# Two graph layers and a mixture of experts on one core: layer 1's source-by-node matrices are stored and read again in layer 2, and the sums of expert rows are made earlier

### What is the reference?

```
def _gcn_conv(x, src, dst, ew, W, b, n_nodes):
    xW = x @ W
    deg = segment_sum(ew, dst, n_nodes) + 1.0
    dinv = rsqrt(deg)
    norm = dinv[src] * ew * dinv[dst]
    agg = segment_sum(norm[:, None] * xW[src], dst, n_nodes)
    agg = agg + (dinv * dinv)[:, None] * xW
    return agg + b

h1 = relu(_gcn_conv(layernorm(x), src, dst, ew, W1, b1, n))
h2 = relu(_gcn_conv(h1, src, dst, ew, W2, b2, n))
x = x + h2
tokens = layernorm(x)
# each token to the 2 best of 8 experts, weights normalised
out = tokens
for e in range(8):
    h = gelu(tokens @ w1[e] + b1[e])
    out = out + combine[:, e:e + 1] * (h @ w2[e] + b2[e])
return x + out
```

### What was edited?

Layer 2 takes layer 1's division into slots (64 of three groups, 33 of four, one of one), and gathers 325 groups. Layer 1 stores each finished matrix to DRAM in pieces of up to four blocks, and VectorE waits for these stores before it clears the matrix for the next one. In layer 2, TensorE runs 196 steps beside the groups: 98 blocks with the first two ranges side by side (256 columns), then 98 with the third (128 columns); each step needs one load of 128 rows of the table and one of the stored matrix, with two buffers of each. The order of the blocks changes with it. Fetching of expert rows moves from 11 to 9 slots behind, their sum from 12 to 9 slots behind and to an earlier place in VectorE's slot, and the store of the output ahead of the expert tiles' stores in SyncE's slot.

```diff
-NG2 = NG
-PER2 = [R] * NI
+NG2 = NG1
+PER2 = PER
-ORDER2 = list(range(NB - 1, -1, -1))
+ORDER2 = [*range(NB - 1, NB - 1 - AT_SLOT, -1), *range(EARLY - 1, -1, -1), *range(NB - 1 - AT_SLOT, EARLY - 1, -1)]
-BEHIND, KEEP = 11, 16
+BEHIND, KEEP = 9, 16
+CHUNKS = -(-HB // BLOCKS)
+BLOCKS1 = PH * PIECES * HB
+PASSES = -(-PH // 2)
+STEPS2 = PASSES * NB
+STEP2_AT = [R + j * (CUM[AT_SLOT - 3] - 2 * R) // STEPS2 for j in range(STEPS2)]
+SUM2_AT = [STEP2_AT[(q + 1) * NB - 1] + 1 for q in range(PASSES)]
+    amat = nc.dram_tensor("amat", [PASSES, NB, P, 2 * DW], F32).ap()
...
+        def store_mat(j):
+            p, c, b = j // (PIECES * HB), j // HB % PIECES, j % HB
+            n = min(BLOCKS, HB - b)
+            if b == 0:
+                sp.wait_ge(s_mat, sum(place <= BLOCK_AT[j] for place in TILE_AT))
+            to = amat[p // 2, c * HB + b:c * HB + b + n, :, p % 2 * DW:(p % 2 + 1) * DW].rearrange("b p d -> p b d")
+            sp.dma_start(to, mat_nodes[:, b:b + n, :]).then_inc(s_matout, 16)
...
+                        if j % HB % BLOCKS == 0:
+                            store_mat(j)
...
+        def load_dense(j):
+            b, u, width = j % NB, j % 2, DW * parts_of(j // NB)
+            sp.wait_ge(s_block, BLOCKS1 + max(0, j - 1))
+            sp.dma_start(rows2[u], ytab[1][b * P:(b + 1) * P, :]).then_inc(s_rowsin[u], 16)
+            sp.dma_start(mats2[u][:, 0:width], amat[j // NB, b, :, 0:width]).then_inc(s_rowsin[u], 16)
...
-            if i > 1:
-                for n in range(TAT[i - 2], TAT[i - 1]):
-                    store_tile(n, i - 1)
-            if i > BEHIND + 1:
-                store_sum(i - BEHIND - 1)
+            if i > BEHIND:
+                store_sum(i - BEHIND)
+            tiles = range(TAT[i - 2], TAT[i - 1]) if i > 1 else []
+            steps = [j + 2 for j, n in enumerate(STEP2_AT) if CUM2[min(i, NI)] <= n < CUM2[min(i + 1, NI)] and j + 2 < STEPS2]
+            for n in range(max(len(tiles), len(steps))):
+                for j in steps[n:n + 1]:
+                    load_dense(j)
+                if n < len(tiles):
+                    store_tile(tiles[n], i - 1)
...
-                if n == CUM2[i] + 1 and i > BEHIND:
+                if n == min(CUM2[i] + 1, CUM2[i + 1] - 1) and i > BEHIND:
                     rows_of(i - BEHIND)
...
+        def dense2(j):
+            q, b, u = j // NB, j % NB, j % 2
+            width = DW * parts_of(q)
+            if b == 0:
+                wait(pe, s_dense, PH * PIECES + q if q else 0)
+            pe.wait_ge(s_rowsin[u], landed2(j))
+            for k in range(KD):
+                m = pe.matmul(psT[:, k * D:k * D + width], rows2[u][:, k * P:(k + 1) * P], mats2[u][:, 0:width],
+                              start=b == 0 and k == 0, stop=b == NB - 1 and k == KD - 1, skip_group_check=True)
+            m.then_inc(s_block, 1)
+
+        def step2(n):
+            group(1, n)
+            for j, at_n in enumerate(STEP2_AT):
+                if at_n == n:
+                    dense2(j)
...
             if n + 1 < PH * PIECES:
+                v.wait_ge(s_matout, MOUT + (n + 1) * CHUNKS * 16)
                 link(v.memset(mat, 0.0))
...
+        def dense_sums2(n):
+            v.wait_ge(s_block, BLOCKS1 + (n + 1) * NB)
+            for p in range(parts_of(n)):
+                column = words(v, tcol[0:1, 2 * n + p:2 * n + p + 1], 1, PAD, DUMMY)[0]
+                for k in range(KD):
+                    to = accT[:, k, bass.ds(column, DW)]
+                    then(v.scalar_tensor_tensor(to, psT[:, k * D + p * DW:k * D + (p + 1) * DW], is_plain[:, 0:1], to, ALU.mult, ALU.add))
+            v.sem_inc(s_dense, 1)
...
             turn2(0)
+            if i > BEHIND:
+                sum2(i - BEHIND)
             if s:
                 linear2(s)
...
             turn2(1)
-            if i > BEHIND + 1:
-                sum2(i - BEHIND - 1)
```

More of the change, by code:

```diff
@@ L121 @@
 TILE, TILE_AT, BLOCK_AT, SUM_AT = dense_places()
+CHUNKS = -(-HB // BLOCKS)
[4 more added lines that the diff above has]
+SUM2_AT = [STEP2_AT[(q + 1) * NB - 1] + 1 for q in range(PASSES)]
+assert SUM2_AT[-1] < CUM[AT_SLOT - 1]
 assert SUM_AT[-1] < CUM[AT_SLOT + 1]
@@ L290, in build @@
     x22 = new[:, 11 * D:12 * D]
+    rows2 = [new[:, (12 + u) * D:(13 + u) * D] for u in range(2)]
+    mats2 = [new[:, (14 + u) * D:(15 + u) * D] for u in range(2)]
     TOT, STARTS, RANK, BASE, CNT = (slice(8 * n, 8 * n + 8) for n in range(5))
@@ L394, in build @@
     s_square = sem("s_square")
-    s_gcol = sem("s_gcol")
+    s_gcol = sem("s_gcol_matout")
+    s_matout, MOUT = s_gcol, 16
     s_rwt = sem("s_rwt")
@@ L534, in wait, with parts_of, landed2 @@
             eng.wait_ge(s, count)
+    def parts_of(q):
+        return min(2, PH - 2 * q)
+    def landed2(j):
+        r = j % 2
+        return 16 * (len(range(r, BLOCKS1, TB)) + 2 * (j // 2 + 1))
     def uses(k):
@@ L657, in store_sum @@
             sp.dma_start(out[b * P:b * P + n, :], got[c % 2][1][0:n, :]).then_inc(m_out[c % 2], 16)
+        def load_dense(j):
[3 more added lines that the diff above has]
+            sp.dma_start(mats2[u][:, 0:width], amat[j // NB, b, :, 0:width]).then_inc(s_rowsin[u], 16)
+        sp.wait_ge(s_matout, MOUT + PH * PIECES * CHUNKS * 16)
         load_x(1)
+        for j in range(2):
+            load_dense(j)
         for i in range(1, NI + 2):
@@ L662, in _ @@
                 load_x(i + 1)
-            if i > 1:
-                for n in range(TAT[i - 2], TAT[i - 1]):
-                    store_tile(n, i - 1)
-            if i > BEHIND + 1:
-                store_sum(i - BEHIND - 1)
-        for c in range(NI + 1 - BEHIND, NI + 1):
+            if i > BEHIND:
[4 more added lines that the diff above has]
+                for j in steps[n:n + 1]:
+                    load_dense(j)
+                if n < len(tiles):
+                    store_tile(tiles[n], i - 1)
+        for c in range(NI + 2 - BEHIND, NI + 1):
             store_sum(c)
@@ L916, in _ @@
                 act.wait_ge(s_dense, PH * PIECES)
+                act.wait_ge(s_matout, MOUT + PH * PIECES * CHUNKS * 16)
                 act.dma_start(w1_s, ew1.rearrange("e (k p) n -> p e k n", p=P)).then_inc(s_experts, 16)
@@ L1370, in _ @@
             tiles = range(TAT[last - 1], TAT[last]) if last > 0 else []
-            if groups:
-                group(1, groups[0])
+            for n in groups[0:1]:
+                step2(n)
             if last > 0:
@@ L1376, in _ @@
                 lin2(s)
-            if groups:
-                group(1, groups[1])
+            for n in groups[1:2]:
+                step2(n)
             for j, n in enumerate(tiles[0:2]):
                 hidden2(n, j, last)
-            if groups:
-                group(1, groups[2])
+            for n in groups[2:3]:
+                step2(n)
             if s:
@@ L1391, in _ @@
             for n in groups[3:]:
-                group(1, n)
+                step2(n)
             for j, n in enumerate(tiles[2:]):
@@ L2025, in turn2 @@
                         selection(q + R)
+                    for n, at_n in enumerate(SUM2_AT):
+                        if NG1 + at_n == q:
+                            dense_sums2(n)
             turn2(0)
+            if i > BEHIND:
+                sum2(i - BEHIND)
             if s:
@@ L2046, in _ @@
                 counts2(s)
-        for c in range(NI - BEHIND, NI + 1):
+        for c in range(NI + 1 - BEHIND, NI + 1):
             sum2(c)
```

### What does the profiler show before the change?

The page is one execution under the profiler, slowest core; times in us unless marked ns, Lnnn a source line. Parts: engine busy times, 40 slices in busy tenths (PEclk is TensorE's granted clock), DMA queues, the critical chain, the costliest instruction groups (busy, mean ns, idle before and its releaser), DMA issues.

```text
span 4530.7 us, 70283 instructions
## 1 busy us (share of the span) xinstructions
PE 3653.3 (81%) x21363; PEld 3144.7 (69%) x21364; DVE 2483.3 (55%) x9841; ACT 837.1 (18%) x2926; POOL 2976.5 (66%) x3128
## 2 busy tenths in 40 slices
PE   7778788877878887778888878888888888888884
PEld 6467677766776776667767767777767777767773
DVE  6768568646557543246655554554555555555542
ACT  4301001000000000012222222222222222222221
POOL 3177767767677777767766666666666666666652
PEclk9889999989899997779877887777778777687776
DMA  6445555555564555334434443334344334343431
GB/s 144 116 135 152 176 154 150 167 158 171 158 178 121 162 165 151 111 105 128 126 115 115 121 119 110 113 115 116 114 116 121 110 115 119 111 120 116 115 107 62
DMA packets 355172, 586.62 MB, mean 129 GB/s; under 512 B 69474, under 2 KB 255573, under 8 KB 354792
## 3 DMA queue, kind: packets, MB, share of 16 engines
q0 software_dynamic: 147072, 401.80, 31.8%
q1 hardware_dynamic: 200542, 175.22, 12.3%
q10 hardware_dynamic: 7178, 5.02, 0.5%
HBM read 473.15 MB, written 108.62 MB: 128 GB/s over the span
## 4 chain that ended last, share of the span: by engine, by line
PE 37%; POOL 25%; DMA 15%; issue 13%; DVE 7%; ACT 2%; SPq 1%; DVEq 1%; POOLq 0%; ACTq 0%
POOL msg L724 21%; PE part L1209 12%; PE psY L1362 7%; DMA msg<-ytab,srcT 6%; PE psY L1360 4%; DMA old<-ytab 4%; DMA out<-new 4%; PE psY L1276 3%; POOL new L752 3%; PE psY L1268 2%; PE psD L1209 2%; PE psD L1351 2%; PE psG L1159 2%; DVE wbuf L1869 1%; DVE sel L1662 1%
## 5 line engine op out<-in xcount | busy, mean ns | idle before, releaser
L724 POOL DMA_INDIRECT msg<-ytab,srcT x2868 | 2738.2, 955 | 1052.6 <-issue 847.4
L1209 PE MATMUL part<-sel,msg 128*128 128x96 f32 x8880 | 1367.9, 319 | 436.5 <-DMA msg<-ytab,srcT 435.7
L1209 PEld LDWEIGHTS part<-sel,msg 128*128 128x128 f32 x8880 | 1311.8, 233 | 474.3 <-DMA msg<-ytab,srcT 434.8
L1662 DVE TENSOR_SCALAR sel<-iota,relT,ewT 128x96 f32<-128x96 f32 x2868 | 769.0, 342 | 2.0 <-ACT accbuf L835 1.2
L1671 DVE TENSOR_TENSOR accbuf<-accbuf,part 128x192 f32 x555 | 195.6, 352 | 975.9 <-PE part L1209 925.4
L752 POOL DMA_INDIRECT new<-ytile,gidx x196 | 188.4, 961 | 410.9 <-DMA out<-new 358.1
L1362 PE MATMUL psY<-wbuf,new 128*128 128x256 f32 x1080 | 396.9, 502 | 0.0
L1268 PE MATMUL psY<-wbuf 128*128 128x196 f32 x1072 | 290.5, 375 | 116.2 <-DVE wbuf L1869 78.5
L1209 PE MATMUL psD<-sel,msg 128*128 128x96 f32 x2592 | 333.7, 285 | 32.9 <-DMA msg<-ytab,srcT 32.8
L1209 PEld LDWEIGHTS psD<-sel,msg 128*128 128x128 f32 x2592 | 326.4, 203 | 39.2 <-DMA msg<-ytab,srcT 37.4
L1362 PEld LDWEIGHTS psY<-wbuf,new 128*128 128x128 f32 x1080 | 231.1, 237 | 147.2 <-issue 120.7
(11 more groups left out here) (282 smaller groups left out, 3683.3 us busy)
## 6 DMA issues: line engine op xcount, KB each, us to landing
msg<-ytab,srcT POOLq DMA_INDIRECT x2868
old<-ytab SPq DMA_DIRECT2D x294, 128.0 KB, 3.3
ytile<-new SPq DMA_DIRECT2D x270, 128.0 KB
ytile<-gb SPq DMA_DIRECT2D x66, 512.0 KB
ytab<-xS SPq DMA_DIRECT2D x99, 128.0 KB
ytab<-msg SPq DMA_DIRECT2D x98, 128.0 KB, 1.8
accbuf<-in_x SPq DMA_DIRECT2D x97, 128.0 KB, 3.0
xS<-in_x SPq DMA_DIRECT2D x97, 128.0 KB
```

Source lines behind the costliest of these rows:

```text
L724: pool.indirect_dma_start(msg[:, r * GT + j, :], None, ytab[q >= NG1], bass.IndirectOffsetOnAxis(ap=srcT[:, g * GT + j:g * GT + j + 1].bit ...
L1209: m = pe.matmul(slot[:, h * W:(h + 1) * W], msg[:, tile0 + j, h * P:(h + 1) * P], sel[:, sel0 + j, :], start=(j == 0), stop=(j == GT - 1))
L1662: t = v.tensor_scalar(sel[:, r * GT + j, :], iota[:, 0:W], relT[:, g * GT + j:g * GT + j + 1], ewT[:, g * GT + j:g * GT + j + 1], ALU.is_e ...
```

### How long did it take before?

| | before |
|---|---|
| time, median of 3 | 4563.05 us (4543.62 to 4564.27) |
| profiled execution, its own time | 4532.48 us, span 4530.7 us |
| mean granted TensorE clock | 0.834 |
| TensorE busy | 3653.3 us (81%) |
| GpSimd busy | 2976.5 us (66%) |
| VectorE busy | 2483.3 us (55%) |
| ScalarE busy | 837.1 us (18%) |
| DMA | 586.62 MB, mean 129 GB/s |

### Did it help?

Run time went down by 9.3%.

The changed kernel takes 4135.07 us (median of 4, 4128.43 to 4139.56) against 4561.34 us before: a ratio of 0.9072, 95% interval 0.9045 to 0.9098, so 9.3% faster.

A forecast was written before the change was run, and what follows sets the result against it. GpSimd was taken to pace layer 2, with TensorE and its dependences taking over after the change. Slots of 2224 us against 2646 save 420, about 10 back in the tail, perhaps 15 lost in layer 1: 4140 us, range 4000 to 4290.

The forecast's parts named there:

- GpSimd as the pacing engine: In layer 2 GpSimd's gathers, fetches, issue and waits make up 2435 of 2450 us; it waited for nothing else.
- The two savings as a sum: In layer 2, 338 us of gathers and most of about 340 us of output-store waits leave GpSimd: 680 us.
- TensorE's price and where it takes over: In layer 2, 171 us of groups leave TensorE, about 200 us of steps come; it takes over before 680 us are gained.
- The clock: TensorE's granted clock in layer 2 rises from 0.78 to 0.85 to 0.9, since the long gaps go.
- The lengths of slots: Layer 2's slots, 27 us now, become 22 us for 64 of three groups and 24 for 34 others: 420 us less.
- the tail: After layer 2's slots: about 10 us back.
- Layer 1: In layer 1, 19 MB of stores and waits for them before each clearing of the matrix cost perhaps 15 us.
- What could have made it slower: Step loads behind stores land late (196 waits of 3.3 us, 647 us), sums hold VectorE: 4600 us; chance of slower 0.04.

### Why was the prediction right, and where its steps missed?

**What made the kernel faster.** In layer 2 GpSimd set the pace, and a good part of its time it waited to fetch expert rows, because the buffer was freed only by an output store behind the slot's last expert tile. With only the fetch, sum and store of expert rows moved forward, the kernel took 4260.61 us, 6.1% less (ratio 0.9389): the wait, 315.3 us between 2000 and 4450 us before, vanished from the slots, and a slot went from over 25 us to 22.7. With only the stored matrices and 67 groups fewer to gather, it took 4530.87 us, 0.2% less (ratio 0.9976): most of the time saved became more of that same wait, 555.2 us against 315.3, and the 57.6 us that layer 2's slots still gained were nearly lost again in layer 1, where storing the matrices put the first slot back by 53.5 us. Both together gave 9.3%. So the earlier fetch, sum and store are the main cause. The matrices bring the time down by a further 3.4% (0.9072 against 0.9389), and they can do so because the wait is gone: the 64 slots of three groups need at most 14 operations of GpSimd, and fell from 22.7 to about 20 us.

**GpSimd as the pacing engine.** Right. Of 2450 us in layer 2 before, 2435 were GpSimd's gathers, its fetches, their issue and its waits, and this was read as the limit. With the wait for output stores removed alone, a slot came out at GpSimd's 18 operations of 1.26 us, 22.7 us.

**The two savings as a sum.** This step failed, though the total hid it. The prediction added 338 us of gathers and about 340 us of waiting, and let TensorE take a part back. Each is about the right size as time of GpSimd, but they aren't two gains. The wait ended a loop through TensorE, ScalarE, SyncE and GpSimd; with 338 us of gathers taken out inside this loop, the wait grew by 240 us. Layer 2's slots became 57.6 us shorter with the gathers taken out alone, 269.4 us shorter with the wait taken out alone, and 434.3 us with both. The chain of waits of the kernel before held the loop (start us, length us, what), and the prediction read it as a cost to be added:

```profile
2675.72 0.33 SPq L652
...
2676.11 1.82 DMA out<-new
...
2678.72 0.94 POOL new L752
...
2684.96 2.77 DMA msg<-ytab,srcT
...
2687.77 3.38 PE part L1209 x16
...
2695.56 0.34 SPq L652
```

SyncE stores the last expert tile and then an output, GpSimd's fetch waits for that store, the gathers stand behind the fetch, TensorE waits for the gathers, and 20 us later SyncE is at the last tile of the next slot.

**TensorE's price and where it takes over.** The 196 steps' products were put at about 200 us; they are busy 184.6 us. But leaving them out gives nothing back: without the products the kernel took 4137.09 us, without the whole steps 4127.57, against 4135.07. So this step failed as a price to be taken off the gain. Between 2600 and 3000 us the products took 45.94 us; without the steps TensorE was busy only 7.7 us less, at a clock of 0.83 instead of 0.90. So the steps take the place of slower work more than of idle time. Whether TensorE would set the slots' length if its clock had stayed at 0.90, these runs don't show.

**The clock.** The number came out: 0.85 to 0.9 was expected in layer 2, and it was 0.90 between 2600 and 3000 us, 0.78 before. The reason given, that the long waits for gathers go, explains only a part. With the earlier sums alone, where these waits came to 60.2 us instead of 156.4 between 2300 and 3300 us, the clock was 0.83 between 2600 and 3000 us; with both changes but no steps, where TensorE waited for no gather in that window, it was 0.83 too. The rest of the rise came with the steps.

How far a long wait and a slow group go together can be seen in single groups. With the matrices stored and read again but the expert rows handled as before, the group right behind a wait of 5.46 us took 3.73 us. In the changed kernel three groups followed each other without a wait for a DMA (start us, length us, chain of waits):

```profile
2909.71 3.56 PE part L1254 x16
...
2915.17 1.76 PE part L1254 x16
...
2918.74 1.76 PE part L1254 x16
```

1.76 is half of 3.56: the two levels of 1.2 and 2.4 GHz. The Trainium skill, TensorE: Matmul & The Clock Gate, section "HAM oscillation — how this bites in real kernels", describes a matmul kernel that falls back to the lower clock after each wait for a DMA. The traces agree in part: the group behind the wait of 5.46 us ran at the lower level, but in the same run one behind a wait of 1.68 us took 2.02 us, and ahead of the 3.56 us above no wait for a DMA stands in 20 us. The lower level begins there at about 2900 us, behind idle times of TensorE of 2.38 and 1.04 us in which it waited for VectorE and ScalarE.

**The lengths of slots.** The total was right since two errors met. The slot of before was taken as 27 us, layer 2's whole time by 98, start and tail included; it was 2457.1/97 = 25.3. The slots after were put at 22 and 24 us, and were about 20 and 22.6. So 420 us were predicted by terms each too long, and the slots gave 434.3. That is luck: with 25.3 us for before, the same lengths after would have given about 255 us. The terms as written also come to about 4156 us ahead of the 10 us for the tail (4563 less 422, plus 15), not to the 4140 us forecast; the tail became 6.7 us shorter.

**Layer 1.** Storing the matrices there was put at 15 us; measured 48 by the first slot of layer 2. This term was mis-sized. (That slot begins at 1971.6 and 1980.2 us in the two kernels that store no matrix, at 2015.9 to 2037.9 us in the five that store each once, so 48 is good to some 20 us.) The cause that was named, waits for the stores before the matrix is cleared, wasn't it: VectorE's idle time there was 6.3 us before and after. With the stores made twice the kernel took 4213.23 us, so the loss does come from what is stored. Half of it is shown to be loads of table rows that come late: between the first and the last product with these rows 49.4 us were added, and TensorE's wait for them grew by 24.3 us, from 102.7 to 127.0; with the stores made twice it was 195.8 us. In the other half TensorE was busy 25.3 us longer with the same work; why, no run shows. The Trainium skill, DMA: Bandwidth & Descriptors, section "Queues, rings and completion order", says that SyncE owns one row of rings, one ring on each DMA engine, and that each DMA engine takes the descriptors of a ring in order. The growing wait fits it, since a load behind a store then starts later; but it would also grow if loads and stores only shared the DMA engines, and no run tells the two apart.

**What could have made it slower.** Loads behind stores in SyncE's order and sums that hold VectorE: in the changed kernel neither happened. TensorE waited 2.7 us for the matrices' loads, and VectorE 7.5 us for the fetched rows. With the sum moved behind the norm in VectorE's slot the first of them did begin: TensorE waited 52.0 us for the loads, and the kernel took 4176.4 us.

**What stays open.** What holds a slot of three groups at about 20 us, over GpSimd's 14 x 1.26 = 17.6. The steps' own time isn't enough to explain it: without them the kernel took 4127.57 us, but TensorE's clock was lower as well. A loop of dependences (router counts, places, sums and norm on VectorE, then TensorE's second half of the slot) would fit, since without steps TensorE waited 45.8 us for the norm instead of 20.5 (2300 to 3300 us). TensorE with its clock, which fell to 0.83 without the steps, would as well. The run with the sum moved behind the norm, which was to shorten the loop, delayed loads too and doesn't tell them apart. Open is also which of the three moves, the earlier fetch, the earlier sum or the earlier output store, it takes to remove GpSimd's wait; they were only run together.

### What carries over to other kernels?

Before pricing work taken from the pacing engine, ask whether one of its waits closes a loop back to itself: if so, most of the saved time can turn up in that wait, here 555 us for 315, and the loop has to be opened first. Two changes that give 0.2% and 6.1% alone can give 9.3% together, so test them apart before adding them up. Work that fills gaps of an engine can be free, as 185 us of matmuls were here. But read a run with such work left out together with the granted clock: here it fell from 0.90 to 0.83, so that run doesn't show by itself that the engine wasn't the limit.

### What did the runs show of the hardware that wasn't expected?

TensorE's busy time hardly followed its work: with the steps' products left out, 45.94 us between 2600 and 3000 us, it fell from 364.92 to 351.30 us in that window, while the granted clock went from 0.90 to 0.84.

TensorE's clock also fell to its lower level with no wait for a DMA ahead: in the changed kernel a group of 16 records took 3.56 us at 2909.71 us with none in the 20 us before it, and the next two groups took 1.76 us each.

GpSimd can be at its limit at 76% busy: with the earlier sums alone it was busy 757.55 us between 2300 and 3300 us, and from 2000 to 4170 us it waited only 9.1 us; the rest of its time went to issuing its operations, 0.3 us each.

Storing the 19 MB of matrices once moved the first slot of layer 2 by 48.0 us; storing them a second time moved it by another 83.5. TensorE's wait for rows grew by 24.3 us and then by 68.8. Why the second helping costs more is open.
